# Slot numbers copied by ScalarE, and transposes only of the chunks that an expert has

### What is the reference?

```python
vals, idx = jax.lax.top_k(x @ Wg + bg, 2)          # x: (6250, 256), 64 experts
gates = jax.nn.softmax(vals, axis=-1)
...
h  = buf[:E * CAP].reshape(E, CAP, D)              # each expert's nodes, gathered by slot
h1 = gelu(einsum('ecd,edh->ech', h, w1) + b1)      # 256 -> 512
h2 = einsum('ech,ehd->ecd', h1, w2) + b2           # 512 -> 256
out = zeros((N, D)).at[tok_s].add(g_s[:, None] * y_s)
```

### Which lines change?

The two small copies of slot numbers move from GpSimd to ScalarE. ScalarE copies the gather's numbers of expert e + 2 at the start of expert e, and the scatter's numbers of expert e at its end, each behind the transfers that last used that buffer. TensorE reads the expert's chunk count before the transposes and branches around the second and third chunk where the expert lacks them; each chunk has a semaphore of its own in place of one for all three. TensorE's and ScalarE's first experts wait for the chunk counts ahead of this.

```diff
+        tokens_t = [sem(f"tokens_t{k}") for k in range(MAIN)]
...
             def load_slots(e, par, first):
 
                 if not first:
-                    pool.wait_ge(tokens_t, e - 1)
-                    start()
-                pool.tensor_copy(slot_idx[:, par, 0, :], gidx[:, bass.ds(e * SLOTCH, MAIN)]).then_inc(slot_copied, 1)
+                    for k in range(MAIN):
+                        pool.wait_ge(tokens_t[k], e - 1)
                 pool.wait_ge(slot_copied, e + 1)
                 start()
...
-            def store_slots(e, par, first):
-                if not first:
-                    for k in range(MAIN):
-                        pool.wait_ge(scattered[par][k], prior_scatter(e, par))
-                    start()
-                pool.tensor_copy(slot_idx[:, par, 1, :], sidx[:, bass.ds(e * SLOTCH, MAIN)]).then_inc(row_copied, 1)
+            def store_slots(e, par):
                 pool.wait_ge(row_copied, e + 1)
-                start()
...
+            def gather_slots(e, par, first):
+                if not first:
+                    for k in range(MAIN):
+                        act.wait_ge(gathered[par][k], nth(e, par) * 16)
+                act.activation(slot_idx[:, par, 0, :], gidx[:, bass.ds(e * SLOTCH, MAIN)], ACT.Copy).then_inc(slot_copied, 1)
+
+            def scatter_slots(e, par, first):
+                if not first:
+                    for k in range(MAIN):
+                        act.wait_ge(scattered[par][k], prior_scatter(e, par))
+                act.activation(slot_idx[:, par, 1, :], sidx[:, bass.ds(e * SLOTCH, MAIN)], ACT.Copy).then_inc(row_copied, 1)
+
+            def expert(e, par, first, ahead=True):
+                if ahead:
+                    gather_slots(e + 2, par, False)
                 act.drain()
...
+                scatter_slots(e, par, first)
...
             def to_sbuf(e):
 
-                dve.wait_ge(tokens_t, e + 1)
+                for k in range(MAIN):
+                    dve.wait_ge(tokens_t[k], e + 1)
...
             def transpose_tokens(e, par):
-                for k in range(MAIN):
+                nch = pe.value_load(nch_i[0:1, bass.ds(e, 1)], min_val=1, max_val=SLOTCH)
+
+                def chunk(k):
                     pe.wait_ge(gathered[par][k], prior_scatter(e, par) + 16)
                     for c in range(DK):
                         last = pe.transpose(banks[k // 2][:, (k % 2) * D + c * P:(k % 2) * D + (c + 1) * P],
                                             xg[:, par, k, c * P:(c + 1) * P], ident[:, :])
-                last.then_inc(tokens_t, 1)
+                    last.then_inc(tokens_t[k], 1)
+                chunk(0)
+                for k in range(1, MAIN):
+                    with pe.If(nch > k):
+                        chunk(k)
+                    with pe.Else():
+                        pe.sem_inc(tokens_t[k], 1)
```

More of the change, by code:

```diff
@@ L240, in graph_moe_kernel @@
         row_copied = sem("row_copied")
-        slot_copied, tokens_t, tokens_s = sem("slot_copied"), sem("tokens_t"), sem("tokens_s")
+        slot_copied, tokens_s = sem("slot_copied"), sem("tokens_s")
+        tokens_t = [sem(f"tokens_t{k}") for k in range(MAIN)]
         l1_done = [sem(f"l1_done{k}") for k in range(MAIN)]
@@ L548, in expert @@
                     load_slots(e + 2, par, False)
-                store_slots(e, par, first)
+                store_slots(e, par)
             load_slots(0, 0, True)
@@ L658, in _ @@
             last_ticks(act, tick)
-            act.wait_ge(gap_ready, 1)
-            act.activation(gate[:, :, 1], gate[:, :, 1], ACT.Exp).then_inc(exp_ready, 1)
             nextra = act.alloc_register("act_nextra")
             act.reg_mov(nextra, 0)
-            def expert(e, first):
+            def gather_slots(e, par, first):
[11 more added lines that the diff above has]
+                    gather_slots(e + 2, par, False)
                 act.drain()
@@ L686, in expert @@
                     act.wait_ge(l1_done[k], e + 1)
-                    if not first:
+                    if not (isinstance(e, int) and e == 0):
                         act.wait_ge(l2_done[k], e)
@@ L696, in expert @@
                             act.sem_inc(h1_ready[k], 1)
-            expert(0, True)
-            with act.Fori(1, EX) as e:
-                expert(e, False)
+                scatter_slots(e, par, first)
+            act.wait_ge(slots_ready, 1)
+            gather_slots(0, 0, True)
+            gather_slots(1, 1, True)
+            act.wait_ge(gap_ready, 1)
+            act.activation(gate[:, :, 1], gate[:, :, 1], ACT.Exp).then_inc(exp_ready, 1)
+            act.wait_ge(tables_done, 1)
+            expert(0, 0, True)
+            expert(1, 1, True)
+            with act.Fori(1, EX // 2 - 1) as i:
+                expert(i * 2, 0, False)
+                expert(i * 2 + 1, 1, False)
+            expert(EX - 2, 0, False, False)
+            expert(EX - 1, 1, False, False)
             for g in range(NB):
@@ L1336, in expert @@
                             pe.sem_inc(l2_done[k], 1)
+            pe.wait_ge(tables_done, 1)
             transpose_tokens(0, 0)
-            pe.wait_ge(tables_done, 1)
             expert(0, 0, True)
```

### What did one profiled run look like?

The page is one execution under the profiler, slowest core; times in us unless marked ns, Lnnn a source line. Parts: engine busy times, 40 slices in busy tenths (PEclk is TensorE's granted clock), DMA queues, the critical chain, the costliest instruction groups (busy, mean ns, idle before and its releaser), DMA issues.

```text
span 3727.6 us, 45147 instructions
## 1 busy us (share of the span) xinstructions
PE 2110.0 (57%) x10214; PEld 1740.1 (47%) x10263; DVE 1250.8 (34%) x3095; ACT 394.9 (11%) x1350; POOL 2068.1 (55%) x2118
## 2 busy tenths in 40 slices
PE   7933434354445456455645555566466778788741
PEld 7922333243334344344433444444344677687631
DVE  9921111112222223333333333334335212222276
ACT  0010000000000000000000001001011222222203
POOL 1056666666666666656655555645551556666632
PEclk6556667667767777777877877778787899999966
DMA  6043333332322222322322222222221445555441
GB/s 235 0 135 88 90 89 91 87 92 85 88 82 83 82 86 84 87 81 82 87 77 78 79 80 75 82 64 80 73 65 40 140 128 167 154 172 157 139 138 69
DMA packets 205310, 362.59 MB, mean 97 GB/s; under 512 B 43337, under 2 KB 126071, under 8 KB 205055
## 3 DMA queue, kind: packets, MB, share of 16 engines
q0 software_dynamic: 93888, 230.63, 21.5%
q1 hardware_dynamic: 104058, 123.31, 10.4%
q10 hardware_dynamic: 7108, 6.43, 0.5%
HBM read 328.57 MB, written 57.52 MB: 104 GB/s over the span
## 4 chain that ended last, share of the span: by engine, by line
issue 25%; another core or an unknown queue 25%; PE 19%; DVE 10%; DVEq 8%; POOL 6%; DMA 2%; POOLq 2%; ACT 1%; ACTq 1%; PEld 0%; SPq 0%; PEldq 0%
PE bank L1173 7%; POOL ring L494 3%; PE bank L1213 3%; PE bank L1153 2%; PE bank L1288 2%; PE bank L1282 2%; POOL y L510 2%; DVEq L285 2%; DVEq L867 1%; DVE acc L1066 1%; DVE slots L875 1%; DMA ring<-nodes,slot_idx 1%; DVE dstq L859 1%; PE bank L1192 1%
## 5 line engine op out<-in xcount | busy, mean ns | idle before, releaser
L467 POOL DMA_INDIRECT ring<-table,ring_idx x792 | 796.4, 1006 | 530.8 <-issue 236.9
L467 POOL DMA_INDIRECT stage<-table,ring_idx x776 | 780.4, 1006 | 467.6 <-issue 260.2
L1173 PE MATMUL bank<-ring,hot 128*128 128x257 f32 x1056 | 277.0, 419 | 187.5 <-DVE hot L861 131.1
L971 DVE TENSOR_TENSOR acc<-acc,bank 128x257 f32 x196 | 82.9, 423 | 737.2 <-remote 545.1
L1173 PEld LDWEIGHTS bank<-ring,hot 128*128 128x128 f32 x1056 | 219.2, 212 | 236.3 <-issue 129.2
L1173 PE MATMUL bank<-stage 128*128 128x257 f32 x1040 | 266.5, 413 | 103.0 <-issue 58.5
L1173 PEld LDWEIGHTS bank<-stage 128*128 128x128 f32 x1040 | 212.8, 208 | 148.5 <-issue 61.7
L510 POOL DMA_INDIRECT y<-ring,slot_idx x192 | 191.9, 1000 | 113.8 <-issue 94.6
L494 POOL DMA_INDIRECT ring<-nodes,slot_idx x192 | 197.8, 1030 | 96.3 <-issue 68.4
L1173 PE MATMUL bank<-ring,stage 128*128 128x257 f32 x528 | 162.1, 474 | 152.0 <-DVE stage L861 81.9
L1282 PEld LDWEIGHTS bank<-ring,stage 128*128 128x128 f32 x1984 | 238.7, 197 | 16.9 <-issue 11.7
(11 more groups left out here) (233 smaller groups left out, 2911.1 us busy)
## 6 DMA issues: line engine op xcount, KB each, us to landing
stage<-in_L_gnn_w_dram SPq DMA_DIRECT2D x128, 512.0 KB
ring<-table,ring_idx POOLq DMA_INDIRECT x792
y<-zeros SPq DMA_DIRECT2D x49, 256.0 KB, 2.6
stage<-y SPq DMA_DIRECT2D x14, 896.0 KB, 7.2
stage<-table,ring_idx POOLq DMA_INDIRECT x776
stage<-in_L_gnn_b_dram SPq DMA_DIRECT2D x64, 128.0 KB
nodes<-yS ACTq DMA_DIRECT2D x49, 128.0 KB
xs<-in_x_dram SPq DMA_DIRECT2D x1, 6144.0 KB
```

The source lines that it names most:

```text
L467: pool.indirect_dma_start(out=ring(q)[:, j, 0:D], out_offset=None, in_=table[:, :], in_offset=bass.IndirectOffsetOnAxis(ap=ring_idx[:, q, ...
L971: dve.tensor_tensor(acc[:, bass.ds(first_tile, 1), :], acc[:, bass.ds(first_tile, 1), :], banks[q % 2][:, 0:D + 1], ALU.add).then_inc(acc_ ...
L1173: last = pe.matmul(bank[:, 0:D + 1], hots[:, j, :], ring(q)[:, j, :], start=j == 0, stop=j == CPG - 1)
```

### How fast was the old version?

| | value |
|---|---|
| time, median of 3 runs (lowest to highest) | 3738.01 us (3735.47 to 3742.27) |
| profiled execution: time, span | 3729.35 us, 3727.6 us |
| expert stage in the trace, 2875 to 3534 us | 659.00 us |
| busy in the expert stage: PE, DVE, ACT, POOL | 534.57, 142.26, 155.70, 419.40 us |
| granted TensorE clock and DMA share in the expert stage | 0.92, 0.49 |

### Faster or slower?

Change in run time: +2.0%.

The changed kernel is slower: 3804.09 us, median of 9 runs (3785.64 to 3829.21), against 3730.56 us of the kernel before (median of 10 runs, 3722.82 to 3742.27) in the same comparison. The ratio is 1.0203, 95% interval 1.0175 to 1.0231.

What follows compares the result with a forecast made beforehand. GpSimd was taken to bound most of the expert stage, TensorE next: 1.7 us saved a round, at most 109 us; floors of 510 to 540 us left the stage at 590 us, 69 less. Forecast 3669 us, range 3640 to 3705.

Steps and rivals of the forecast that it cites:

- GpSimd sets the pace: Expert stage: GpSimd's two copy-and-wait stretches shrink to 0.30 us each, 1.7 us a round, from about 9.6 to 7.9 us.
- ScalarE makes the copies long before GpSimd asks for them: Expert stage: ScalarE, idle for most of each round, has the slot numbers copied early, so GpSimd need not wait.
- At most 109 us won, of which TensorE's own floor leaves 69: Expert stage: at most 109 us over 64 experts; with both engines' floors at 510 to 540 us, 590 us, 69 less.
- Skipping absent chunks takes some 17 us off TensorE: TensorE's transposes: about one absent chunk of 0.27 us an expert skipped, some 17 us, and no waiting for unneeded gathers.
- The strongest way to a slower kernel: ScalarE's copies come behind gelu and older scatters; GpSimd idles as before, about 0.5 us a round added, 3770 us; slower: 0.04.

### Why was the prediction wrong?

The main cause: the copies and the waits on GpSimd looked like idle time and were the breaks that let TensorE through. Without them GpSimd issues its indirect transfers in strings of up to twelve with some 0.30 us between neighbours, and under such strings the flags of TensorE's matmuls come late, and so does all that waits for them: 121 of 341 flags were raised over 2 us behind the recorded end of their matmul, against 2 of 271 in the kernel before. Putting useless pauses back at the two places, with all else of the change kept, took the time from a ratio of 1.0203 to one of 0.9989 (0.9971 to 1.0008) against the kernel before.

- *GpSimd sets the pace, and the two stretches in which it copies slot numbers and waits shrink to the 0.30 us that lie between neighbouring transfers.* They did, wherever results were ready. In the kernel before, three transfers took some 3.7 us and a pause of 1.1 to 1.2 us followed; in the changed one as many as nine in a row were seen 0.30 us apart.
- *ScalarE makes the copies long before GpSimd asks for them.* Right: GpSimd waited 4.5 us for the gather's and 6.9 us for the scatter's numbers in a stage of 750 us.
- *At most 109 us won, of which TensorE's own floor leaves 69.* This step failed. The sum took TensorE's pace from a stretch in which it ran without waiting (7.68 us for two chunks) and held it fixed while GpSimd was sped up; it had no term for what GpSimd's transfers do to TensorE. That stretch lay in a kernel in which GpSimd paused after every three transfers. In the changed kernel gelu waited 251 us, against 7 before, for matmuls that the trace records as ended, and its idle time in all grew by 71 us; the stage grew by 91 us, from 659 to 750, where 69 less were forecast.
- *Skipping absent chunks takes some 17 us off TensorE and frees it from useless waiting.* The work went, and more than forecast: the transposes' busy time fell from 68.8 to 42.7 us. It was worth nothing: with the branches alone, the copies left on GpSimd, the ratio was 1.0003 (0.9988 to 1.0018); the stage took 660 us, and GpSimd still paused after every three transfers.
- *The strongest way to a slower kernel was ScalarE's copies coming behind its gelu and old scatters, 3770 us.* The direction happened, but not this way: with ScalarE's copies kept and GpSimd's pauses put back, the loss was gone.

The dose agrees. With the copies moved to ScalarE and the old transposes kept the ratio was 1.0154 (1.0109 to 1.0200); with one of the two pauses back it was 1.0102 (1.0060 to 1.0145); with both 0.9989. Whether the branches, which cost nothing by themselves, add to the loss once the strings are there is open: the intervals of 1.0154 and 1.0203 overlap.

What counts is time, not GpSimd's waiting. With a memset of 0.8 us in each of the two places, which nobody waits for, the gap was about 0.98 us and the kernel 0.75% faster than before (ratio 0.9925, 0.9903 to 0.9948); with copies of 0.2 us the gap was 0.4 to 0.7 us and the kernel 1.4% slower than before (1.0142, 1.0117 to 1.0166), so most of the loss stayed. So a part of the forecast gain of 1.8% could be had, with GpSimd slower than the change made it. The runs cannot say whether the gap itself counts or the mean pace of the transfers, since both changed together. By what path the transfers hold TensorE up wasn't tested, and stays open. In one place the flag itself was late: two flags with 16 matmuls between them, about 1.9 us of work, were raised 0.16 us apart.

### What carries over to other kernels?

Before idle time is taken out of one engine's string of indirect transfers, ask what runs beside it: the pace of another engine read from a trace holds only for the pauses that stood in that trace. When flags come late and the profile names "remote" for matmuls that it shows as ended, look at what GpSimd issues just then, and try a break of about a microsecond after every few transfers. If a change's parts pull different ways, time them apart: here one part was neutral and the other carried the loss.

### What did the runs show of the hardware?

- A string of GpSimd's indirect transfers, one every 1.3 us, delays the flags of TensorE's matmuls and the taking in of further ones. With strings longer than three, 87 to 121 of the 297 to 345 matmul flags of the stage came over 2 us behind the recorded ends, the latest 8.8 to 11.3 us; without such strings 2 to 8 did, the latest 2.2 to 2.5 us. The flags of ScalarE's and VectorE's instructions came within 0.02 us of their ends in all these kernels. In one expert of the changed kernel, beside nine transfers 0.30 us apart, gelu could begin on the first layer's first chunk 5.6 us late, and matmuls were then taken in two or three at a time with 1.0 us of idling between. Three transfers and a gap of about 0.98 us or more did not do this at large (gelu waited 5 to 69 us in the stage for flags of matmuls recorded as ended), longer strings did (186 to 251 us).
- Full DMA engines don't explain it: their share of the stage was 0.43 in the changed kernel, less than the 0.49 of before. In that expert it was 0.78 from 3153 to 3158 us, where the delay began, and 0.17 from 3158.50 to 3165.00 us, where it went on.
- The granted clock follows: in that expert it was at its higher level, 2.4 GHz, from 3145.0 to 3162.1 us, and at 1.2 GHz from there to 3168.9 us, behind the stretch in which TensorE took in few matmuls.
- The recorded end of a matmul can lie microseconds ahead of its flag, here up to 11.3 us. For when a result can be used, the flag, or who starts on it, is the better clock.
